# First loads on two queues, products in the order of their operands, ones on TensorE until the data is there, and new instruction orders after the attention, in a decoder layer on one core

**Profile.** One profiled execution on the slowest core, in us unless ns is written; L12 is line 12 of the kernel. 1 busy time (PEld: TensorE's weight loads), 2 busy tenths in 40 slices (PEclk: granted clock), 3 DMA queues, 4 the chain that ended last, 5 costly groups with the idle time before them and its releaser, 6 DMA issues.

```text
span 429.7 us, 9875 instructions
## 1 busy us (share of the span) xinstructions
PE 387.5 (90%) x3698; PEld 276.4 (64%) x3698; DVE 304.8 (71%) x912; ACT 237.4 (55%) x347; POOL 240.5 (56%) x338
## 2 busy tenths in 40 slices
PE   3779999999999999999999999799899999988841
PEld 1666676776677776777767767576687784554330
DVE  0646887876887777887778778776414835678886
ACT  2245675556655576566765557364403147779832
POOL 3457876556665566655665556455738240343275
PEclk9779999999999999999999999899999999999955
DMA  7002011000000300000000000000000000000001
GB/s 259 10 2 58 3 15 27 4 8 5 5 3 4 100 2 3 2 4 3 1 2 2 2 2 3 0 2 2 3 1 2 0 2 2 2 2 0 26 24 49
DMA packets 41421, 6.93 MB, mean 16 GB/s; under 512 B 38304, under 2 KB 39968, under 8 KB 41248
## 3 DMA queue, kind: packets, MB, share of 16 engines
q1 hardware_dynamic: 41376, 6.32, 9.0%
HBM read 5.12 MB, written 1.05 MB: 14 GB/s over the span
## 4 chain that ended last, share of the span: by engine, by line
PE 62%; DVE 13%; ACT 8%; DMA 7%; SPq 4%; issue 4%; POOLq 0%; POOL 0%; DVEq 0%; ACTq 0%
PE banks L172 10%; PE banks L146 10%; PE banks L214 8%; PE banks L694 7%; DMA shift<-neg_max 6%; SPq L523 4%; PE banks L152 4%; PE banks L191 4%; DVE unused L352 4%; PE banks L738 3%; PE banks L130 3%; PE banks L165 3%; PE banks L674 2%; PE banks L751 2%; ACT q_hi L305 2%
## 5 line engine op out<-in xcount | busy, mean ns | idle before, releaser
L286 ACT ACTIVATE probs<-banks 128x768 f32<-128x768 f32 (+1 forms) x96 | 84.9, 884 | 114.3 <-PE banks L152 114.3
L352 DVE CUSTOM_DVE_ANT_0 unused<-banks,neg_mask 128x512 bf16<-128x512 f32 (+3 forms) x256 | 112.5, 486 | 38.5 <-PE banks L130 38.5
L451 POOL TENSOR_SCALAR_AFFINE_SELECT probs<-probs 128x256 f32<-128x256 f32 x128 | 51.1, 411 | 112.3 <-ACT probs L286 111.1
L172 PE MATMUL banks<-probs,v_nat 128*64 128x256 f32 (+3 forms) x512 | 74.4, 433 | 0.0
L172 PEld LDWEIGHTS banks<-probs,v_nat 128*64 128x64 f32 x512 | 36.6, 137 | 45.3 <-issue 40.6
L892 POOL TENSOR_TENSOR rstd<-var_e,halves 128x4 f32<-128x4 f32 (+1 forms) x14 | 13.7, 977 | 63.1 <-DVE var_e L967 63.1
L152 PE MATMUL banks<-shift,ones_r 64*128 64x256 f32 (+3 forms) x256 | 43.1, 332 | 6.4 <-DMA shift<-neg_max 6.4
L146 PE MATMUL banks<-q_hi,k_hi 64*128 64x256 f32 (+3 forms) x256 | 44.2, 340 | 1.4 <-ACT probs L286 1.4
L361 DVE SCALAR_TENSOR_TENSOR q_lo<-banks,bias_qk,q_hi 128x512 fp32r<-128x512 f32 x32 | 24.0, 750 | 27.4 <-ACT q_hi L305 27.4
L146 PE MATMUL banks<-q_hi,k_lo 64*128 64x256 f32 (+3 forms) x256 | 42.4, 325 | 0.0
L146 PE MATMUL banks<-q_lo,k_hi 64*128 64x256 f32 (+3 forms) x256 | 42.3, 325 | 0.0
(11 more groups left out here) (125 smaller groups left out, 821.8 us busy)
## 6 DMA issues: line engine op xcount, KB each, us to landing
shift<-neg_max SPq DMA_DIRECT2D x256, 0.5 KB, 2.0
attn_t<-w_qkv SPq DMA_DIRECT2D x1, 1344.0 KB, 7.1
attn_t<-xT SPq DMA_DIRECT2D x4, 256.0 KB, 7.3
x_s<-x_nat SPq DMA_DIRECT2D x1, 1024.0 KB, 4.9
out<-y_out SPq DMA_DIRECT2D x3, 256.0 KB, 2.0
wo_s<-wo SPq DMA_DIRECT2D x1, 512.0 KB, 4.0
neg_mask<-causal SPq DMA_DIRECT2D x1, 256.0 KB, 3.9
w_x_s<-w_x SPq DMA_DIRECT2D x1, 256.0 KB, 2.9
```

The source lines that it names most:

```text
L172: last = mm(o_ps[HALF[h], j * T:S], v_nat[:, v // 2 % 2, j, v % 2, HALF[h]], p_of(v, j, h, 0, S - j * T), start=(j == 0), stop=(j == NT - 1))
L286: nc.scalar.activation(probs[:, v % 2, AT[j]:AT[j] + 2 * n].rearrange("p (h s) -> p h s", h=2), st[:, :, 0:n], ACT.Exp, scale=D ** -0.5).t ...
L352: last = V.tensor_tensor_reduce(out=unused[:, h, at:at + n], in0=mx[:, h, at:at + n], in1=neg_mask[:, S - n:S], scale=-1.0, scalar=3.0e38, ...
L451: return nc.gpsimd.affine_select(out=blk, in_=blk, compare_op=ALU.is_ge, fill=0.0, base=0, pattern=pattern + [[1, T]], channel_multiplier=-1)
```

**Starting point.**

| | us |
|---|---|
| median of 3 runs | 433.71 |
| lowest, highest | 432.34, 434.45 |
| the profiled execution's own time | 432.18 |
| its span | 429.7 |
| TensorE busy | 387.5 (90%) |
| VectorE busy | 304.8 (71%) |
| ScalarE busy | 237.4 (55%) |
| GpSimd busy | 240.5 (56%) |
| mean granted TensorE clock | 0.961 |

**Task.**

```
q, k, v = x Wq + bq, x Wk + bk, x Wv + bv            # 16 heads of 64
a = softmax(causal(q k^T / 8)) v                     # self-attention
x = layernorm(x + concat(a) Wo + bo)
q2, k2, v2 = x Wq2^T, ctx Wk2^T, ctx Wv2^T           # 16 heads of 8
x = layernorm(x + concat(softmax(q2 k2^T / sqrt(8)) v2) Wo2^T)
y = bf16(fp8(bf16(x) / s_in) @ fp8(kernel / s_k) * s_in * s_k) + bias
x = layernorm(x + y)
```

**Modification.** At the start: x of batch 0 is issued by ScalarE, ahead of its table load; SyncE issues the weights of pair 0 and pair 1 as two DMAs, then the constants, then the six other pairs. GpSimd fills `ones_r` before anything else and signals it. TensorE multiplies ones by ones ten times (into a bank that nobody reads until later) before the first projection and five times after it; it waits for the constants and the filled tiles only then. In `project` the three products come as high by high, low w by high x, high w by low x, and each low half is waited for just before its product.

```
-            sp.dma_start(w_all[:, 0, :, :], w_qkv[:, 0, :, :]).then_inc(w_in, 16)
+            for p in (0, 1):
+                sp.dma_start(w_all[:, p, :, :], w_qkv[:, p, :, :]).then_inc(w_in[p], 16)
...
-                    sp.dma_start(w_all[:, 1:, :, :], w_qkv[:, 1:, :, :]).then_inc(w_rest_in, 16)
+                    sp.dma_start(w_all[:, 2:, :, :], w_qkv[:, 2:, :, :]).then_inc(w_rest_in, 16)
...
         def _(act):
+            nc.scalar.dma_start(x_t[:, 0, :], xT[:, 0:S]).then_inc(x_in[0], 16)
             act.preload_act_table_set("natural_log_exp_and_others")
...
+            nc.gpsimd.memset(ones_r[:, :].bitcast(f32), 1.0).then_inc(ones_out, 1)
             split_w(0)
             nc.gpsimd.memset(kept["halves"][:, :], -0.5)
             nc.gpsimd.memset(ones64[:, :], 1.0)
-            nc.gpsimd.memset(ones_r[:, :].bitcast(f32), 1.0)
...
                     if b == 0:
-                        pe.wait_ge(w_lo_out, p + 1)
+                        pe.wait_ge(w_hi_out, p + 1)
                     if p == 0:
-                        pe.wait_ge(x_lo_out, b + 1)
+                        pe.wait_ge(x_hi_out, b + 1)
...
-                for c, (w, x) in enumerate(((w_hi, x_hi), (w_hi, x_lo), (w_lo, x_hi))):
+                for c, (w, x) in enumerate(((w_hi, x_hi), (w_lo, x_hi), (w_hi, x_lo))):
+                    if part == 0 and c == 1 and b == 0:
+                        pe.wait_ge(w_lo_out, p + 1)
+                    if part == 0 and c == 2 and p == 0:
+                        pe.wait_ge(x_lo_out, b + 1)
...
-            pe.wait_ge(w_in, 16)
-            pe.wait_ge(const_in, CONSTS)
-            pe.wait_ge(filled, 1)
+            def keep_busy(n):
+
+                for _ in range(n):
+                    mm(su[:, 0:128], ones_r[:, :].bitcast(f32), ones_r[:, :].bitcast(f32), start=True, stop=True)
+
+            pe.wait_ge(ones_out, 1)
+            keep_busy(10)
             for u in range(-2, LAST):
                 if u == -1:
-                    pe.wait_ge(w_rest_in, 16)
+                    keep_busy(5)
+                    pe.wait_ge(const_in, CONSTS)
+                    pe.wait_ge(filled, 1)
                 slot(u)
```

After the attention: the written orders of TensorE, ScalarE, GpSimd and VectorE and the table `USES` are new throughout, with the same calls, and the two halves of the second layer norm of batch 3 change engines: the scale of half "a" goes from VectorE to GpSimd, that of half "b" from GpSimd to VectorE. One line of it:

```
-        SCALED = {"pool": "10 11 12 13 20 21 31 23b 32".split(), "dve": "30 22 23a 33a 33b".split()}
+        SCALED = {"pool": "10 11 12 13 20 21 31 23a 32".split(), "dve": "30 22 23b 33a 33b".split()}
```

More of the change, by code:

```diff
@@ L74, in self_attention @@
         x_in = [sem(f"x_in{b}") for b in range(B)]
-        w_in, w_rest_in, const_in = sem("w_in"), sem("w_rest_in"), sem("const_in")
+        w_in = [sem(f"w_in{p}") for p in (0, 1)]
+        w_rest_in, const_in = sem("w_rest_in"), sem("const_in")
         x_hi_out, x_lo_out, w_hi_out, w_lo_out, filled = (
             sem("x_hi_out"), sem("x_lo_out"), sem("w_hi_out"), sem("w_lo_out"), sem("filled"))
-        v_part, qk_part = sem("v_part"), sem("qk_part")
+        v_part, qk_part, ones_out = sem("v_part"), sem("qk_part"), sem("ones_out")
         q_done, k_done, v_done = sem("q_done"), sem("k_done"), sem("v_done")
@@ L791, in _ @@
-            f(1); p(3, 1); o(3, 1); u(3); z(3, "a"); z(3, "b"); x(2); f(2); x(3, "a"); f(3, "a"); x(3, "b")
-            f(3, "b")
+            scores(31, 0); sums(30); y(0, 0); context(); y(0, 1); scores(31, 1); y(0, 2); y(1, 0); y(0, 3)
+            weigh(30); scores(31, 2); y(2, 0); y(1, 1); t(0); y(1, 2); q(0); y(1, 3); y(2, 1); m(0, 0); m(0, 1)
+            sums(31); m(0, 2); m(0, 3); weigh(31); m(0, 4); y(2, 2); m(0, 5); m(0, 6); m(0, 7); t(1); y(2, 3); r(0)
+            q(1); y(3, 0); m(1, 0); s(0, 0); m(1, 1); y(3, 1); m(1, 2); s(0, 1); m(1, 3); t(2); y(3, 2); m(1, 4)
@@ L794, in _ @@
+            s(3, 3); p(3, 0); p(3, 1); o(3, 0); o(3, 1); u(3); z(3, "a"); z(3, "b"); x(2); f(2); x(3, "a")
+            f(3, "a"); x(3, "b"); f(3, "b")
         @block.scalar
@@ L1035, in fp8 @@
                 V.tensor_tensor(xq[:, b % 2, c], nan, neg, ALU.subtract).then_inc(quant_out, 1)
-            inverse(30); add(1, 0); stats(1, 0); normalise(30); add(1, 1); q(0); stats(1, 1); m(0, 0); m(0, 1)
-            inverse(31); normalise(31); m(0, 2); m(0, 3); m(0, 4); m(0, 5); m(0, 6); m(0, 7); q(1); add(1, 2)
-            m(1, 0); m(1, 1); m(1, 2); m(1, 3); stats(1, 2); m(1, 4); m(1, 5); m(1, 6); add(1, 3); m(1, 7); q(2)
-            m(2, 0); m(2, 1); stats(1, 3); m(2, 2); o(0, 0); m(2, 3); o(0, 1); m(2, 4); m(2, 5); o(1, 0); add(2, 0)
-            m(2, 6); q(3); m(2, 7); stats(2, 0); m(3, 0); o(1, 1); m(3, 1); m(3, 2); add(2, 1); m(3, 3); stats(2, 1)
-            m(3, 4); power_of_two(0); fp8(0); m(3, 5); m(3, 6); m(3, 7); o(2, 0); o(2, 1); power_of_two(1)
-            add(3, 0); stats(3, 0); fp8(1); add(2, 2); stats(2, 2); scale(3, 0); scale(2, 2); o(3, 0); add(3, 1)
-            power_of_two(2); stats(3, 1); o(3, 1); fp8(2); add(2, 3, "a"); stats(2, 3, "a"); add(2, 3, "b")
-            stats(2, 3, "b"); scale(2, 3, "a"); add(3, 2); power_of_two(3, "a"); stats(3, 2); fp8(3, "a")
+            inverse(30); add(1, 0); stats(1, 0); add(1, 1); normalise(30); q(0); m(0, 0); m(0, 1); stats(1, 1)
+            m(0, 2); inverse(31); m(0, 3); normalise(31); m(0, 4); m(0, 5); m(0, 6); m(0, 7); add(1, 2); stats(1, 2)
+            m(1, 0); q(1); m(1, 1); m(1, 2); m(1, 3); m(1, 4); m(1, 5); q(2); m(1, 6); add(1, 3); m(1, 7)
+            stats(1, 3); m(2, 0); m(2, 1); m(2, 2); o(0, 0); m(2, 3); o(0, 1); m(2, 4); m(2, 5); m(2, 6); m(2, 7)
+            add(2, 0); stats(2, 0); o(1, 0); q(3); m(3, 0); o(1, 1); m(3, 1); m(3, 2); m(3, 3); power_of_two(0)
+            add(2, 1); stats(2, 1); fp8(0); m(3, 4); m(3, 5); m(3, 6); m(3, 7); power_of_two(1); add(3, 0); o(2, 0)
+            o(2, 1); fp8(1); stats(3, 0); add(2, 2); stats(2, 2); scale(3, 0); add(3, 1); scale(2, 2); stats(3, 1)
+            power_of_two(2); o(3, 0); o(3, 1); fp8(2); add(2, 3, "a"); add(2, 3, "b"); stats(2, 3, "a")
+            stats(2, 3, "b"); add(3, 2); stats(3, 2); power_of_two(3, "a"); scale(2, 3, "b"); fp8(3, "a")
             power_of_two(3, "b"); fp8(3, "b"); add(3, 3, "a"); stats(3, 3, "a"); add(3, 3, "b"); stats(3, 3, "b")
```

55 lines of the change are left out of this document (27 added, 28 removed), and 13 rows, old and new, of the table USES.

**Forecast.** TensorE was taken as the bound, busy 90% of the span and nearly always between about 33 and 403 us. Terms -2.0 - 0.7 - 0.7 - 0.4 + 0 = -3.8 took 433.71 to 429.9 us, range 427.0 to 433.0.

**Effect.** Change in run time: -0.73%.

The changed kernel took **430.1 us** at the median of 12 runs (428.14 to 433.73), the kernel before 432.78 on the same chip (12 runs, 430.44 to 436.04). The ratio is 0.9927, with an interval from 0.9898 to 0.9956: 0.7% faster, just over what this kernel's measurement can tell from no change. Run again later (e5), it took 430.59, ratio 0.9947 (0.9911 to 0.9982).

A forecast was written before the change was run, and what follows sets the result against it.

The forecast's parts named there:

- The start, -2.0 and -0.7: First projection at full clock after the ten ones, -2.0 us; higher clock afterwards for unit 1's q_hi copies, -0.7 us.
- I am wrong if the products of ones all take 0.5 us: Failure sign at the start: forecast expected ones of about 0.5 us each from about 1.1 us, then 0.3.
- Rival 3: At the start, ones do not raise the clock; projection and following stretch stay slow: 437.0 us, chance 0.06.
- the 5.1 us: Upper limit of what reduced clock in three stretches after the first projection cost; the forecast took only 0.7 of it.
- x lands hardly earlier: Start loads: issuing x from ScalarE brings little, since issuing engines share 16 DMA engines; the sum counted no gain.
- Rival 4: At the start, x lands later beside pair 1's weights, first gain 1.65 instead of 2.0: 430.3 us; inside forecast's 0.52 chance.
- The five ones, 0: Second slot: five products of ones fill 1.45 us of a 1.54 us gap at full clock, costing nothing; +1.06 if low.
- The new orders, -0.7 and -0.4: Late orders: earlier y_b copy and moved batch 2 statistics, -0.7 us at batch 3's u; fewer waits before 392 us, -0.4.
- -0.4 upstream: TensorE's waits ahead of 392 us, 2.3 of 6.7 us, change by -0.4 us, bounds -2.3 and +1.5.
- The end part, 0, between +0.65 and -0.9: Batch 3's end: +0.65 us if the clock stays low from 409 us, 0.9 saved if up; 0 taken as halfway.
- gaps above 1 us between 340 and 400 us: Failure sign: the prediction is wrong if TensorE shows such gaps in that stretch of the changed profile.
- the transpose of `o_n` of batch 3 about 4 us earlier than 409.65: Sign expected near the end of the changed profile: u of batch 3 about 4 us sooner than before.

The follow-up runs named there:

- e5: The changed kernel run again unchanged as a control: 430.59 us, ratio 0.9947 to the kernel before.
- e1: The changed kernel's start, with the orders of the kernel before after the attention: 431.02 us, ratio 0.9959 to the kernel before.
- e10: e8 plus three products of constants ahead of u and two ahead of z of batch 3: 428.75 us, ratio 0.9902 to the kernel before.
- e4: The changed kernel with x of batch 0 issued by SyncE between the weights of pairs 0 and 1: 430.13 us, ratio 0.9918 to the kernel before.
- e6: The changed kernel without the five products of ones in the second slot, the ten kept: 432.26 us, ratio 0.9987 to the kernel before.
- e7: The changed kernel with the old end of batch 3: adds and statistics in turn, half "a" scaled on VectorE: 431.65 us, ratio 0.9967.
- e8: The changed kernel with seven products of constants ahead of the sums of unit 30, where TensorE waits for attn_t: 429.48 us, ratio 0.9922.
- e3: The changed kernel without any products of ones, neither the ten nor the five: 430.87 us, ratio 0.9942 to the kernel before.
- e2: The start of the kernel before, with the changed kernel's new orders after the attention: 432.23 us, ratio 0.998 to the kernel before.
- e11: The changed kernel with x on SyncE's queue as in e4 and the seven constants of e8: 428.17 us (6 runs), ratio 0.9887.
- e12: The changed kernel with e4, e7, e8 and e10 together, and twelve ones at the start: 426.64 us (6 runs), ratio 0.9858.
- e9: The changed kernel with thirteen products of ones at the start instead of ten: 430.78 us, ratio 0.9933 to the kernel before.

**Why the prediction was right, and where its steps were not.**

**The number was right** (430.1 measured, 429.9 forecast, 427.0 to 433.0), and so was the most likely sign. That it hit within 0.2 us is in part luck. The forecast took 3.8 us off 433.71; the kernel before, run beside the changed one, stood at 432.78, and the gain was 2.7 us there and 3.2 in e5. Of its steps some were right for the reason given, and some offset each other.

**The start, -2.0 and -0.7.** e1 measures both at once: 0.41% of 433.2, 1.8 us (0.3 to 3.2). By the profiles, S is at 304.7 on the average of the eight kernels with two queues and ones (after, e1, e5 to e10) and at 306.7 in the two with the old start: 1.9 us. The agreement is worth little, since S varies by over 5 us among the eight. So the -2.7 was too large by about a third. Two things in it failed. First, it let the ten ones raise the clock before x, with one rise between 4.5 and 6.0 us and no idleness behind it. In five of the nine profiles with ten ones they took 4.64 us or 0.01 less, 0.46 each (after, e4, e6, e7, e8), so the clock had not risen by their end, which is what "I am wrong if the products of ones all take 0.5 us" named. They ended at 5.27 to 5.69, and the first x product came at 5.84 to 6.79, so they were not the cover that the sum took them for. Second, the projection at the upper level was priced at 1.98 us. In e1 TensorE starts it at 5.84, as forecast, but it takes 2.85, so that the first maxima come 1.14 us earlier than before and not 2.0. The first maxima of the eight lie between 10.23 and 12.96. Rival 3, which had 0.06 as a state of the kernel, is in truth what happens in a part of its runs: after and e7 had five ones in 2.50 us, as it priced them, but not the 1.7 us behind them, and not in the median.

The start's gain seems not to come from the ones at all, which the sum made its cover. Without them e3 is 0.6% faster than before, and the rest gives 0.2% of that (e2). The prediction put the order of the products at almost nothing. By the rows it gives 0.73 us: the first product of x starts 0.76 us behind the start of x's high half in e3 (5.84 - 5.08) and 1.49 in before (6.47 - 4.98) and e2. That leaves about half of the 1.8 us without a row of its own, and no run has the order alone.

The -0.7 for the clock afterwards rested on faster copies of unit 1. What took its place is a longer wait for the DMAs of the maxima. TensorE's waits from 10 to 36 us, before and then after (engine, line, releaser: total, times, longest):

```profile
PE banks L152 <- DMA shift<-neg_max: 2.4, 3, 1.1
```
```profile
PE banks L153 <- DMA shift<-neg_max: 4.4, 3, 1.8
```

In the other kernels with ones it is 3.3 to 5.3. In e1 TensorE reaches the first of these scores at 14.77 us instead of 17.11, sooner, and waits 1.80 us instead of 0.82. In the changed kernel's own profile it comes at 16.92, and the maxima land 0.8 us later than before. That waits would eat the gain is what the prediction feared when it let most of the 5.1 us stand. The Trainium skill ("TensorE: Matmul & The Clock Gate", Part 1) says that the point of the rise varies and that the ramp costs under 1% of a typical span. The first maxima of the same start differ by 2.7 us here, 0.6% of the span, of which some 1 us is the landing of x: the traces agree.

**The loads.** "x lands hardly earlier" was right: its high half starts between 5.08 and 6.03 in the nine profiles with two queues (5.6 on the average), and at 4.98, 6.38, 5.32, 5.74 and 5.52 with one (before, e2, e4, e11, e12; also 5.6). Rival 4 had the right collision and the wrong victim: it is the weights that come late, cast at 4.94 to 5.88 instead of 3.19 to 3.44, and their low half then meets `x_lo`. The Trainium skill's rule ("Trainium Kernel Development and Optimization", Key Constraints) that several issuing engines share 16 DMA engines agrees with these rows. That the constants, the split of the weights and the order of the products cost nothing was not tried one by one.

**The five ones, 0.** Perhaps not nothing: without them (e6) the clock fell in the second slot, as it did before, and with them it stayed up where it was up (e1, e9). The prediction only asked whether they delay. What they bring at the median is open, since e3 without any ones was not slower.

**The new orders, -0.7 and -0.4.** Measured together with the end part in e2: -0.9 us, between -2.2 and +0.4. The profiles say how it comes about. From R to U the new orders take 16.1 us in eleven profiles and 16.6 in e11, the old ones 17.1 and 18.0 (before, e1), so the named step gained 1.0 to 1.9, more than 0.7. The 0.9 between the two old ones is the clock: in e1 it falls at about 404 us, inside the exponentials' product `p`, and in before only behind 408. Before and e1, timelines:

```profile
405.23 1.92 PE L751 MATMUL banks<-p_t,vx 77*32 77x512 f32 x16 [0.52 <-ACT p_t L828]
```
```profile
403.29 2.53 PE L765 MATMUL banks<-p_t,vx 77*32 77x512 f32 x16 [0.52 <-ACT p_t L842]
```

In all twelve profiles of the new orders the clock is still up at U, whose four records take 0.66 us there against 1.11 in both of these. But S to R became longer, 88.1 to 88.2 instead of 87.1 where the clock stays up (e8, e10, e12; before) and 89.7 instead of 88.7 where it falls (e5, e9; e1); part of that is work which now stands ahead of R instead of behind it, such as `f(0)`. From S to U nothing is left in the first case (104.2 to 104.3 for 104.2), 0.8 in the second (105.84 for 106.68), which is e1's fall at 404. So the "-0.4 upstream", bounded by +1.5, was of the other sign, +1.0, in these profiles. (Its other bound, 2.3 us, is 2.1 by the rows of TensorE's waits from 330 to 392 us.) Over both kinds of run the profiles of the old rest are too few (two) to give a mean.

**The end part, 0, between +0.65 and -0.9.** Its two cases are both real: U to F is 12.8 us with z slow, 0.3 longer than the 12.47 before, and 11.45 with z fast, 1.0 shorter. Of the eight profiles of new orders without constants in them (after, e2 to e7, e9; e7 has the old end) four have the one and four the other. Taken as halfway it came out, though the profiles do not say what decides between the two; e7 prices the order itself at 0.1 to 0.3 us.

**What the prediction did not see** is the fall behind the wait of 1.77 us at S. The profiled run of before has the wait but not the fall; every other profile that leaves it open has the fall (nine of nine), the old rest of e1 too. The e1 profile shows that it belongs to the old orders too: S to R is 88.7 us there and 87.1 in before. It costs 1.67 us, nearly as much as the whole start brings. The sign with "gaps above 1 us between 340 and 400 us" looked only behind it. Another sign, the transpose of `o_n` of batch 3 about 4 us earlier than 409.65, did not come: it stood at 411.54 in the first profile of the changed kernel and at 409.79 in the second, with this fall in both.

**What stays open.** Why the wait at S brought no fall in the profile of before, and what brought the one at 390 us in e11. Whether the idle time ahead of x decides the start: with 0.25 to 0.61 us or none the projection was fast or became so (e1, e4, e6, e9, e12), with 0.68 to 1.52 it was slow or fell back in five profiles (after, e5, e7, e8, e10) and not in a sixth (e11). And the new orders' own worth, which lies within what five rounds can tell.

**What to carry to other kernels.**

A product of constants pays where TensorE waits in the middle of its own chain and long work follows, not only at the kernel's start: seven of them in one wait gave 1.67 us by the profiles, and 1.1 us at the median, which is within what the intervals leave open; ten at the start and five behind the first projection gave no more than 0.2%, which no interval here tells from nothing. Look for each wait of over a microsecond whose successors show longer records than their kind, and read that in the records' durations rather than in the clock column. A wait is no sure sign either way: the same one brought no fall in one profile of ten, and e11 has a fall without one. And one profile of before and one of after are not a comparison when the same code of the start reaches the same scores at 32.92 us in one profile and at 36.07 in another (e8, e10); landmarks that all profiles share make them one.
